# Two first loads on a second queue, all others held until they have landed, and six warming pairs in place of nine

### Which function is being tuned?

```python
q = (src @ Wq + bq).reshape(B, N, h, dh).transpose(0, 2, 1, 3)      # N = 256, D = 128, h = 8, dh = 16
k = (src @ Wk + bk).reshape(B, N, h, dh).transpose(0, 2, 1, 3)
attn = softmax(einsum('bhid,bhjd->bhij', q, k) / sqrt(dh), axis=-1)
for r in range(4):                                                 # one value projection for each code
    v_r = (src @ Wv[r] + bv[r]).reshape(B, N, h, dh).transpose(0, 2, 1, 3)
    out = out + einsum('bhij,bhjd->bhid', attn * (adj_matrix == r)[:, None], v_r)
x = _ln(src + out @ Wo + bo); x = _ln(x + gelu(x @ W1 + b1) @ W2 + b2)
# then twice: Wh = h @ W; e = leaky_relu(Wh1 + Wh2.T); att = softmax(where(adj > 0, e, -9e15), axis=1); att @ Wh
# then layer norm, relu feed-forward, layer norm
```

### What does the change do?

SyncE issues x of the first batch, then waits until that and `w_early` have landed before it issues anything else. `w_early` and `cols` are issued by ScalarE, on its own queue, ahead of its table load. The warming matmuls are six, not nine. Nothing else differs.

```diff
@@ block.sync
                 sp.dma_start(x_t[:, 0, :], a["x_t"][:, 0:N]).then_inc(x_in[0], 16)
-                sp.dma_start(w_early[:], a["w_early"]).then_inc(early_in, 16)
-                sp.dma_start(cols[:], a["cols"]).then_inc(cols_in, 16)
+
+                sp.wait_ge(x_in[0], 16)
+                sp.wait_ge(early_in, 16)
                 sp.dma_start(x_t[:, 1:B, :], a["x_t"][:, N:B * N].rearrange("d (b i) -> d b i", i=N)).then_inc(
                     x_in[1], 16)
                 sp.dma_start(adj_in[:], a["adj_t"]).then_inc(adj_in_sem, 16)
@@ block.scalar
             def _(act):
+                act.dma_start(w_early[:], a["w_early"]).then_inc(early_in, 16)
+                act.dma_start(cols[:], a["cols"]).then_inc(cols_in, 16)
                 act.preload_act_table_set("natural_log_exp_and_others")
@@ block.tensor
-                keep_busy(9)
+                keep_busy(6)
                 project(0); scores(0, 0); project(1); scores(0, 1); project(2); scores(1, 0); project(3); scores(1, 1)
```

### What does the profiler show before the change?

One profiled execution on the slowest core, in us unless ns is written; L12 is line 12 of the kernel. 1 busy time (PEld: TensorE's weight loads), 2 busy tenths in 40 slices (PEclk: granted clock), 3 DMA queues, 4 the chain that ended last, 5 costly groups with the idle time before them and its releaser, 6 DMA issues.

```text
span 126.5 us, 2460 instructions; the slowest of 8 cores (125.0 to 126.5 us)
## 1 busy us (share of the span) xinstructions
PE 105.4 (83%) x900; PEld 74.4 (59%) x900; DVE 101.1 (80%) x260; ACT 80.8 (64%) x179; POOL 41.1 (32%) x54
## 2 busy tenths in 40 slices
PE   6959889994979999899799999865977999899700
PEld 6925565552544647346455897744765697888600
DVE  0308997999978995999999657987899899998570
ACT  4045965500567669982855999899679976775410
POOL 6000599995012201045023301740436007224000
PEclk9999999999999999999999999999999999999995
DMA  4999996000000000000000000000000000010111
GB/s 76 125 279 289 306 262 224 2 0 0 5 0 0 8 0 0 0 8 0 0 5 0 3 0 0 0 5 0 3 0 0 0 0 3 5 41 0 47 44 49
DMA packets 2592, 5.66 MB, mean 45 GB/s; under 512 B 400, under 2 KB 1680, under 8 KB 2448
## 3 DMA queue, kind: packets, MB, share of 16 engines
q1 hardware_dynamic: 2576, 5.45, 15.9%
HBM read 4.93 MB, written 0.52 MB: 43 GB/s over the span
## 4 chain that ended last, share of the span: by engine, by line
DVE 34%; PE 33%; ACT 23%; issue 7%; DVEq 0%; ACTq 0%
PE pair L439 6%; DVE probs_one L675 5%; PE bank L483 5%; ACT hid L342 5%; PE pair L464 4%; DVE hid L792 4%; DVE row_max L657 4%; DVE hid L797 4%; PE bank L391 3%; ACT v_base L355 3%; DVE heads_qk L757 3%; DVE stat L746 3%; ACT probs L302 2%; PE pair L558 2%; ACT L335 2%
## 5 line engine op out<-in xcount | busy, mean ns | idle before, releaser
L250 POOL TENSOR_TENSOR resid<-heads_qk,rows 128x256 f32<-128x256 f32 x12 | 12.1, 1008 | 51.3 <-DVE heads_qk L757 51.3
L657 DVE TENSOR_REDUCE row_max<-pair 128x4 f32<-128x1024 f32 x16 | 19.0, 1218 | 4.3 <-PE pair L439 4.2
L675 DVE SCALAR_TENSOR_TENSOR probs_one<-adj_in,probs 128x1024 f32<-128x1024 int32 x16 | 21.3, 1354 | 0.9 <-ACT probs L302 0.8
L302 ACT ACTIVATE probs<-pair 128x1024 f32<-128x1024 f32 x16 | 15.8, 1019 | 5.1 <-PE pair L469 5.0
L558 PE MATMUL pair<-w_late,hid 128*128 128x128 f32 x96 | 12.9, 280 | 1.1 <-ACT hid L342 0.9
L439 PE MATMUL pair<-heads_qk 32*128 32x256 f32 x128 | 9.2, 399 | 4.8 <-DVE row_max L657 2.8
L558 PEld LDWEIGHTS pair<-w_late,hid 128*128 128x128 f32 x96 | 11.7, 192 | 2.3 <-ACT hid L342 2.2
L547 PE MATMUL pair<-heads_qk,w_late 128*128 128x256 f32 x48 | 11.9, 385 | 0.0
L342 ACT ACTIVATE hid<-pair,cols 128x256 f32<-128x256 f32 x24 | 9.8, 477 | 2.1 <-PE pair L547 2.0
L439 PEld LDWEIGHTS pair<-heads_qk 32*128 32x128 f32 x128 | 6.1, 184 | 8.2 <-issue 4.5
L483 PE MATMUL bank<-probs,v_base 128*32 128x256 f32 x128 | 10.2, 387 | 0.6 <-DVE mixed L735 0.6
(11 more groups left out here) (118 smaller groups left out, 208.6 us busy)
## 6 DMA issues: line engine op xcount, KB each, us to landing
adj_in<-in_adj_t SPq DMA_DIRECT2D x1, 1024.0 KB, 9.3
w_late<-in_w_late SPq DMA_DIRECT2D x1, 768.0 KB, 14.2
rows<-in_rows SPq DMA_DIRECT2D x1, 704.0 KB, 12.9
w_late<-in_w_late SPq DMA_DIRECT2D x1, 512.0 KB, 10.6
x_tok<-in_x_tok SPq DMA_DIRECT2D x1, 512.0 KB, 11.4
out_t<-x_tok SPq DMA_DIRECT2D x4, 128.0 KB, 2.1
x_t<-in_x_t SPq DMA_DIRECT2D x1, 384.0 KB, 5.6
wv<-in_w_v SPq DMA_DIRECT2D x1, 256.0 KB, 9.5
```

What stands on the lines that cost most here:

```text
L250: nc.gpsimd.tensor_tensor(resid[b][:], unit[b], over_tokens(ROW_G[n]), ALU.mult).then_inc(resid_step, 1)
L302: nc.scalar.activation(probs[:, b % 2, q, :], pair[at % 3][:].rearrange("p g i -> p (g i)"), ACT.Exp).then_inc(exp_done, 1)
L657: nc.vector.tensor_reduce(row_max[:, b % 2, c, 2 * half:2 * half + 2, :].rearrange("p g j -> p (g j)"), pair[at % 3][:].rearrange("p g (j ...
L675: nc.vector.scalar_tensor_tensor(out=heads(probs_one[:, q, :]), in0=code, scalar=1.0, in1=src, op0=ALU.is_equal, op1=ALU.mult).then_inc(ma ...
```

### How fast was the old version?

| | |
|---|---|
| time, median of 3 runs | 128.13 us (128.04 to 128.25) |
| the profiled execution | 128.42 us, span 126.5 us on core 2 |
| spans of cores 0 to 7 | 125.6, 126.3, 126.5, 126.0, 125.0, 126.2, 126.4, 125.3 us |
| busy on core 2 | PE 105.4, VectorE 101.1, ScalarE 80.8, GpSimd 41.1 us |
| chain that ended last | VectorE 34%, PE 33%, ScalarE 23%, issue 7% |
| HBM read | 4.93 MB, in the first 22 us |

### What did the forecast say?

The first 18 us up to max_copy(0) were taken to bound the change: 1.40 us removed, adjacency delay leaving 0.5 gained, late-bias cores losing 0.6; mixed, 0.3 us less: 127.8 us, range 127.1 to 128.9.

### Did it help?

Slower: a run takes 1.2% more time than it did.

The changed kernel takes 129.69 us (129.60 to 129.83, 5 runs) against 128.18 us before: 1.012 times, 95% interval 1.0102 to 1.0137. It is slower. The profiled execution took 129.70 us. Its cores differ far more than those of before: 127.8, 125.0, 126.4, 127.9, 124.4, 127.3, 124.1 and 127.6 us for cores 0 to 7, where before all lay between 125.0 and 126.5. Two cores are faster than any was before, and four are slower than any was. (In this execution die 0 was 1% longer than die 1 at a lower mean clock; the other four took 129.60 to 129.83 us without that, with slowest cores of 127.8 or 127.9 us, so it can be used here.)

The account below looks back on a forecast made before the run.

Parts of the forecast that it names:

- 1.40 us for three pairs: TensorE's warming at the kernel start: three of nine pairs removed, 4.21 x 3/9 = 1.40 us, if first inputs arrive by 3.87.
- later rise of the clock: TensorE's early work ends sooner, so its clock rises later and scores slow; counted only within the 128.9 us outcome.
- worst case: First 18 us: whole 1.2 us delay stays with value biases and adjacency, TensorE's clock rises later; 128.9 us; slower had 0.35.
- likeliest case: Whole kernel: max_copy(0) gains 0.5 us on the slowest core, late-bias cores lose 0.6; mixed, 0.3 us less, 127.8 us.
- The first term: TensorE's start: three warming pairs fewer save 1.40 us; alone this would start max_copy(0) at 16.5 instead of 17.90.
- the step at which all meet: max_copy(0), where TensorE's and ScalarE's early work meet; 17.90 us before on the slowest core, predicted 17.4; everything behind follows.
- ScalarE's work behind the adjacency: ScalarE from the adjacency's landing to max_copy(0): 4.9 us, read on core 4 from 12.11 to 17.02.
- the other term on the losing side: GpSimd, ahead of the split feeding max_copy(0): value biases waited for until 16.49 on core 6; such a core loses 0.6 us.
- the expected gain: Whole kernel: 0.3 us less, 127.8 us; faster given 0.46.
- the delay of the adjacency: Adjacency load: issue 1.2 us later, half taken back, landing at 12.5 instead of 11.9; max_copy(0) at 17.4, gaining 0.5, not 1.4.

### Why was the prediction wrong?

1. **The main cause.** Three of nine warming pairs fewer let TensorE finish its first stretch of work about 1 us earlier, and on some cores its clock was then still, or again, at the lower level when the scores of batch 0 and the next projections ran. On the core that shows it most plainly three groups of matmuls of 1.13 to 1.15 us took 2.06 to 2.09, 2.8 us more in sum. Part of that is hidden behind VectorE's maxima and the start was 1.1 us earlier; what is left puts the third projection 1.4 us later (13.63 against 12.27 us), and the span is 1.3 us longer (127.8 us, against 126.5 on the slowest core before). The time is that of the slowest of eight cores, and 11 of 40 core spans of the changed kernel were over 127 us, where the kernel before had 2 of 280 (one run of 137.38 us left out). With nine pairs put back, and all loads held as in the change, the kernel took 128.21 us; with six pairs alone in the kernel before, 129.97 us; the kernel before took 128.12 us beside both. The two runs cross over: the pairs carry the loss and the load order does not.

2. **The step that failed.** The prediction subtracted 1.40 us for three pairs and carried the rest along at the durations of before, with score groups of 1.15 us. It named a later rise of the clock, but only in its worst case and together with late loads, at 128.9 us. That later rise should have been in the sum of the likeliest case. The trace of before had the sign: TensorE started at 1.05 or 1.06 us on every core, yet the first projection took 2.04 us on one core and 1.03 on another, so the moment at which the clock rises differs from core to core by more than 2 us. On the last of them it rose only about when the first projection ended, at 7.1 us. The change ended this stretch at 5.2 to 6.8 us and put some of eight cores on the wrong side: of four cores whose first projection ran wholly at half speed (2.03 to 2.05 us), two had the clock up for their first scores at 7.4 us and two did not, at 7.6 and 8.4. The Trainium skill, "TensorE: Matmul & The Clock Gate", Part 1 (the HAM clock gate), states that the throttled clock is the default, that activity releases it, and that the window watched runs free and does not restart with the kernel. The spread over cores with the same start, first projections of 1.03 to 2.04 us, agrees with this.

3. **The first term was right as a movement.** The first projection was to start at 3.87 instead of 5.1 us. It started at 3.8 to 4.1 on seven cores and at 4.8 on one, where the query weights were late. On the slow cores the clock ate this lead.

4. **The adjacency was rightly delayed, and did not set the end.** It was to be issued at 3.8 us and to land at 12.5; it was issued at 4.1 to 5.1 and landed between 10.1 and 13.7, and at 13.1 on the slowest core. max_copy(0), named as the step at which all meet, was to start at 17.4 and started at 19.3 to 19.5 on the two slowest cores. It then waited for TensorE, not for ScalarE's work behind the adjacency. That work was put at 4.9 us, which included a wait of 0.26 us for TensorE; where nothing else held it up it took 4.5. On the four cores that kept their clock in this stretch max_copy(0) started at 16.0 to 16.9 us. On one of them the adjacency did set it, as the prediction had it (12.4 + 4.5 = 16.9); the other three waited for TensorE.

5. **Late value biases, the other term on the losing side, were real on single cores.** They were waited for until 16.5 us on one core before, on one with nine pairs and the held loads, and on one with three of nine pairs moved behind the projection. The core with nine pairs took 128.4 us, as the clock fell behind the wait. They were not what slowed the slow cores of the changed kernel, where GpSimd had them at 14.4 to 15.2 us.

6. **The hold has a share, through the clock.** On two cores of the changed kernel the x of batches 1 to 3, held until about 4 us, came at 9.2 and 9.6 us. TensorE waited 0.8 and 1.8 us for it and soon ran at half speed. With nine pairs the second projection started at 8.5 us or later, no core of that profile waited for x, and the kernel took 128.21 us. With six pairs ahead and three behind the projection one core waited 1.2 us for x and kept its clock. So the late x looks like a second trigger of the same mechanism; that it was one is read from two cores and not shown by a run of its own. Without the hold but with the second queue the kernel took 132.61 us, as the small columns then landed 4.1 to 7.1 us after their issue instead of 2.6 to 3.7.

7. **Where the expected gain went.** With six pairs ahead of the projection and three behind it the middle core of a run takes 124.9 instead of 125.7 us, but the slowest is unchanged at 126.4 and the kernel takes 128.2 us. In the profile of that run the slowest core had late inputs: its adjacency came at 14.06 us, and ScalarE's 4.5 us behind that put max_copy(0) at 18.59. There, with the clock kept up, the delay of the adjacency that the prediction feared did set the slowest core, if only just: its value biases came at 16.5 us, and TensorE's part of the same step was done at 18.4. The same pairs in the old load order gave 128.6 us, and there the two slowest cores had late query weights and first scores at the low clock. That a late input on one of eight cores takes the gain is read from one profile of each kernel; no run with inputs that are never late was made, so the size of that share stays open. A clock that falls later takes gain as well: one core of the changed kernel lost about 1.6 us so, behind a wait of 1.77 us near 29 us (it was 0.7 us behind another core ahead of that stretch and 2.3 us behind it at 34 us).

### What carries over to other kernels?

A warming matmul that stands in the critical path is not a cost that can be taken away at its duration: what counted here was until when TensorE's early work ran (to 5.6 to 7.1 us with nine pairs, 5.2 to 6.8 with six), and the cushion must hold for the core on which the clock rises last and the input comes last. Put the filler where the engine waits for others anyway (behind the first projection it cost nothing), and look at all cores' first groups, as a mean clock of 0.98 hides a stretch that costs 1.3 us. When small first loads go to a second queue, hold the large ones until they have landed; without that the second queue made the small load later, not earlier.

### What did the runs show of the hardware?

- The granted clock of the profile can miss a stretch. On core 0 of the changed kernel it reads 1.00 in every window from 7 to 14 us, while groups of matmuls take 2.06 to 2.09 us that take 1.13 to 1.15 at full speed. On core 3 the same durations stand beside 0.50. With six pairs and the old load order it reads 1.00 from 8 to 14 us on a core with groups of 2.08 and 2.09 us. In the first microseconds durations are the better clock.
- A short wait can be enough for the clock to fall: 1.72 us without matmuls on one core, after steady work, and the next four took 1.96 us instead of 1.08. The same wait does not always do it: in the changed kernel a wait of 1.77 us near 29 us was followed by half speed on core 2 (1.07 us in place of 0.64), and in the kernel before the same wait of 1.77 us left core 2 at full speed (0.64).
- A transfer of 11 KB behind one of 128 KB on ScalarE's queue took up to 7.1 us while SyncE's queue was full, and 2.6 to 3.7 us when that held only one transfer of 128 KB. The Trainium skill, "DMA: Bandwidth & Descriptors", Queues, rings and completion order, states that each DMA engine goes round between the queues that have work, a packet at a time. By that the small transfer need not wait until the large ones end, and the trace agrees so far: on core 3 the columns landed at 8.3 us and the adjacency, issued at 1.65, at about 11.4. But the 384 KB of x, issued at 1.18 us like the columns, landed at 7.1, so a queue of its own did not make the small transfer early. What a turn between the queues costs, no run shows.
